# Order of the attention products in a cross-attention layer: key tile 2 right behind tiles 1 and 3

## The edit

In rounds 0 and 2 of MAIN the entry pv2 moves from slot 4 and slot 3 to slot 0, right behind pv13. The other rounds and the other tables stay, and so do the orders of the other engines.

```diff
 MAIN = {
     "TENSOR": [
-        {0: ["z2", "pv13"], 1: ["n0"], 2: ["mT", "n1", "V0", "n2"], 4: ["pv2", "n3", "V1", "n4", "n5", "z3", "n6"],
+        {0: ["z2", "pv13", "pv2"], 1: ["n0"], 2: ["mT", "n1", "V0", "n2"], 4: ["n3", "V1", "n4", "n5", "z3", "n6"],
          5: ["oT"], 6: ["n7"], 7: ["pv0", "n8", "K0"], 8: ["Q0"], 9: ["n9"]},
...
-        {0: ["pv13"], 1: ["n0", "mT", "n1"], 2: ["yT0", "yT1"], 3: ["n2", "n3", "pv2", "n4"], 4: ["h0", "n5"],
+        {0: ["pv13", "pv2"], 1: ["n0", "mT", "n1"], 2: ["yT0", "yT1"], 3: ["n2", "n3", "n4"], 4: ["h0", "n5"],
          5: ["h1", "n6", "h2", "n7"], 7: ["pv0", "n8", "h3"], 8: ["oT"], 9: ["h4", "n9"]},
```

## What the kernel has to compute

```python
q, k, v = query @ Wq + bq, ctx @ Wk + bk, ctx @ Wv + bv      # split into 16 heads
scores = einsum('bhqd,bhkd->bhqk', q, k) / sqrt(16)
scores = where(j < i, scores, -1e30)
attn = softmax(scores, axis=-1); attn[:, :, 0, :] = 0
x = layer_norm(query + einsum('bhqk,bhkd->bhqd', attn, v) @ Wo + bo, ln1_g, ln1_b)
out = layer_norm(x + relu(x @ W1 + b1) @ W2 + b2, ln2_g, ln2_b)
```

## Where the time went without the edit

| | |
|---|---|
| median of 3 runs | 621.98 us (621.7 to 623.51) |
| the profiled execution | 623.92 us, span 622.2 us |
| TensorE matmul (PE) busy | 568.1 us, 91% of the span |
| VectorE (DVE) busy | 457.4 us, 74% |
| ScalarE (ACT) busy | 363.5 us, 58% |
| GpSimd (POOL) busy | 324.9 us, 52% |
| attention products, line 970 | 1024 matmuls, 85.4 us, mean 442 ns |
| chain that ended last | PE 60%, DVE 19%, SPq 8% |

### Its profile

How to read it: one execution, slowest core, us unless ns; L and a number is a source line. 1 busy time by engine, 2 the same in 40 slices (tenths; PEclk the granted TensorE clock), 3 DMA queues, 4 the chain that set the end, 5 groups by cost and what they waited for, 6 DMA issues and landing times.

```text
span 622.2 us, 12291 instructions
## 1 busy us (share of the span) xinstructions
PE 568.1 (91%) x4076; PEld 384.1 (62%) x4076; DVE 457.4 (74%) x1607; ACT 363.5 (58%) x647; POOL 324.9 (52%) x441
## 2 busy tenths in 40 slices
PE   6279979999999999999999999999999999899795
PEld 3116425747775677647765677657765686566675
DVE  2396878886789777986789767977788769833845
ACT  3505746777366854778366844777376834584260
POOL 6643425652494635851494546851494515444753
PEclk8758979999999999999999999999999999989998
DMA  7673474263316513273316413263316312100001
GB/s 264 136 150 53 81 138 82 42 138 52 53 36 140 99 25 82 37 169 51 53 41 166 77 30 67 48 158 52 54 45 118 61 31 58 58 13 1 19 17 35
DMA packets 39007, 47.10 MB, mean 76 GB/s; under 512 B 11168, under 2 KB 22304, under 8 KB 38944
## 3 DMA queue, kind: packets, MB, share of 16 engines
q1 hardware_dynamic: 38944, 46.31, 35.5%
HBM read 16.65 MB, written 4.19 MB: 34 GB/s over the span
## 4 chain that ended last, share of the span: by engine, by line
PE 60%; DVE 19%; SPq 8%; issue 6%; ACT 3%; DMA 2%; POOL 1%; ACTq 0%; POOLq 0%; DVEq 0%
PE scratch L912 36%; PE o_ps L970 7%; PE scores_T L953 7%; SPq L439 7%; PE scores L934 7%; DVE scores L768 6%; PE scratch L977 2%; DVE stat L786 2%; ACT x_T_hi L705 2%; DVE maxima L768 1%; DVE y L800 1%; DVE x_T_lo L822 1%; DVE hid_lo L864 1%; DMA probs<-in_L_xattn_Wq_dram 1%; DVE rest L836 1%
## 5 line engine op out<-in xcount | busy, mean ns | idle before, releaser
L768 DVE CUSTOM_DVE_ANT_0 scores<-scores,mask 128x384 f32<-128x384 f32 (+3 forms) x512 | 239.5, 513 | 61.9 <-PE scores L934 60.5
L666 ACT ACTIVATE probs<-scores_T 128x512 f32<-128x512 f32 x320 | 181.1, 597 | 117.6 <-PE scores_T L953 114.0
L548 POOL TENSOR_SCALAR_AFFINE_SELECT probs<-probs 128x512 f32<-128x512 f32 x128 | 80.7, 642 | 186.1 <-ACT probs L666 186.1
L934 PE MATMUL scores<-qk_stack 96*128 96x384 bf16 (+3 forms) x512 | 124.2, 315 | 17.7 <-DMA qk_stack<-qk_part 11.6
L953 PE MATMUL scores_T<-qk_stack 98*128 98x384 bf16 (+3 forms) x512 | 119.2, 306 | 6.3 <-DMA qk_stack<-shift 4.9
L934 PEld LDWEIGHTS scores<-qk_stack 96*128 96x128 bf16 x512 | 40.1, 99 | 76.8 <-DVE maxima L768 32.7
L970 PE MATMUL o_ps<-probs,v_aug 128*32 128x512 f32 (+3 forms) x1024 | 85.4, 442 | 0.0
L912 PE MATMUL scratch<-w_hi,hid_hi 128*128 128x256 f32 x256 | 75.3, 294 | 1.4 <-ACT hid_hi L705 1.4
L953 PEld LDWEIGHTS scores_T<-qk_stack 98*128 98x128 bf16 x512 | 41.5, 99 | 52.0 <-issue 21.2
L912 PE MATMUL scratch<-w_lo,hid_hi 128*128 128x256 f32 x256 | 72.4, 283 | 0.0
L912 PE MATMUL scratch<-w_hi,hid_lo 128*128 128x256 f32 x256 | 72.2, 282 | 0.0
(11 more groups left out here) (120 smaller groups left out, 1055.8 us busy)
## 6 DMA issues: line engine op xcount, KB each, us to landing
qk_stack<-qk_part SPq DMA_DIRECT2D x384, 64.0 KB, 2.4
c_in<-in_ctx_T_dram SPq DMA_DIRECT2D x8, 512.0 KB, 5.6
x_in<-in_x_T_dram SPq DMA_DIRECT2D x8, 512.0 KB, 4.4
out_dram<-z SPq DMA_DIRECT2D x16, 256.0 KB, 4.1
y<-in_x_dram SPq DMA_DIRECT2D x7, 512.0 KB, 3.6
probs<-in_L_xattn_W_dram SPq DMA_DIRECT2D x1, 1024.0 KB, 9.2
v_aug<-in_L_xattn_W_dram SPq DMA_DIRECT2D x1, 1024.0 KB, 11.0
qk_stack<-shift SPq DMA_DIRECT2D x64, 4.0 KB, 1.7
```

The costliest lines, as they stand in the source:

```text
L548: nc.gpsimd.affine_select(out=part, in_=part, compare_op=ALU.is_gt, fill=0.0, base=0, pattern=[[0, GH], [1, P]], channel_multiplier=-1).th ...
L666: nc.scalar.activation(dst, bank, ACT.Exp, scale=SCALE).then_inc(exp_done, 1)
L768: last = nc.vector.tensor_tensor_reduce(bank[:, at:at + w], bank[:, at:at + w], earlier, 1.0, LOWEST, ALU.add, ALU.max, top[:, h, qt:qt + 1])
L934: last = nc.tensor.matmul(bank[:, at:at + w], q_stack[0:STACK, g, h, P * qt:P * qt + P], k_stack[0:STACK, g, h, 0:w], start=True, stop=True)
```

## Timing with the edit

The kernel needs nearly the same time, 0.2% less.

The changed kernel takes 621.07 us (619.38 to 622.8, 22 runs) against 622.01 us for the kernel before (620.8 to 623.79, 22 runs). The medians differ by 0.9 us. The ratio is 0.998, with a 95% interval of 0.9971 to 0.9988, so between 0.7 and 1.8 us are gained.

The account below looks back on a forecast made before the run. It took TensorE as the limit in round 0 and a chain through VectorE in round 2. Six joins of 0.14 us gave 0.8 us, round 2 gave 0, so from 621.98 us the likeliest was 621.2, range 619.3 to 623.3.

Parts of the forecast that it names:

- the sum of 0.8 us: Round 0: six joins at 0.14 us each were to gain 0.8 us, with 0 counted for round 2.
- the saving per join: Joining pv2 to pv13 was to save 0.14 us each time, a fixed cost of starting a group.
- Six times: Round 0: the saving of 0.14 us was counted in all six middle iterations.
- no new wait in front of pv2: Rounds 0 and 2: the moved pv2 was to find its data ready in all twelve places, so no added wait.
- Nothing from round 2: Round 2: TensorE's 0.51 us wait for VectorE was to just move to the place pv2 leaves; gain counted as 0.
- The way to a slower kernel: Rounds 0 and 2: later first scores idle VectorE and ScalarE 0.44 us twelve times, 627.3 us; over 0.3% slower: 0.15.

## Afterwards

### Why the prediction was right, and where its sum was not

The direction and the size of the time were as forecast: 621.07 us measured against 621.2. That it came so close is partly luck: in the sum of 0.8 us, the saving per join was too small and the number of joins too large. The range of 619.3 to 623.3 was also wide beside a gain of 0.7 to 1.8.

**Main cause.** A group of attention products that stands alone between other products costs TensorE a fixed 0.23 us or so, on top of its streaming: 0.10 ahead of its first matmul and 0.13 in it. Joining pv2 to pv13 drops one such toll. In round 0 TensorE is the limit (before the change its matmuls show no idle time in that round in iterations 2 to 6), and the round shrinks from 19.30 to 19.04 us in five iterations, 1.3 us in all, inside the 0.7 to 1.8 us measured. With round 0 alone changed the ratio was 0.9976 (0.9963 to 0.9989), the whole gain. With pv2 as early but one score product away from pv13, round 0 took 19.28 us; with the two joined but late, 19.08. In these iterations joining is what counts, not the place. The kernel with the two joined but late was not clearly faster as a whole (ratio 0.999, 0.9975 to 1.0005), as its first middle iteration lost 0.22 us to a wait for ScalarE.

**The saving per join, 0.14 us: mis-sized.** The prediction took it from the groups' own rows, from their own starts on. It overlooked the toll ahead of a lone group, which is in the row of the work before it: score products of 1024 columns took 0.53 us ahead of pv2 and 0.43 ahead of other scores. The whole round shrank by 0.26.

**Six times: it was five.** The first middle iteration has no z2 in round 0, because the batch that z2 would finish does not exist yet. There the turn of the moved pv2 comes before its mask is done; the prediction expected no new wait in front of pv2 anywhere. The timeline of TensorE and its weight loads shows it; the kernel after, round 0 of iteration 1:

```profile
95.98 1.76 PE L970 MATMUL o_ps<-probs,v_aug 128*32 128x384 f32 x24
...
97.09 0.16 PEld L970 LDWEIGHTS o_ps<-probs,v_aug 128*32 128x32 f32 x8 [0.32 <-POOL probs L548]
...
97.67 0.39 PE L953 MATMUL scores_T<-qk_stack 98*128 98x512 bf16 x1
...
103.77 0.39 PE L934 MATMUL scores<-qk_stack 96*128 96x384 bf16 x2 [0.75 <-DVE maxima L768]
```

The joined group takes 1.69 us (97.67 - 95.98), 0.25 over the 1.44 elsewhere, as the weights of pv2 wait for GpSimd's mask. That eats up what joining saves: the fifth score unit (n4) starts 6.73 us into the round, as before. The round then waits 0.75 us for VectorE's maxima, also as before, and takes 14.55 us against 14.56. So the step "no new wait in front of pv2" failed in one of the twelve places, and that place gave no gain. With 0.26 for 0.14 and five for six, the sum would have been 1.3 us in place of 0.8.

**Nothing from round 2: right.** VectorE's chain sets that round. TensorE's wait of 0.51 us ahead of the transpose of the maxima went away and came back as 0.64 us ahead of the fifth score unit; the round stayed at 18.17 us. With round 2 alone changed the ratio was 1.0005 (0.9994 to 1.0015).

**The way to a slower kernel did not come about.** Slot 1 of round 0 does start later, by 0.43 us, and VectorE's first maxima with it. By the fourth unit the order is already 0.23 us ahead of the old one, because pv2 no longer stands there; the idle time that VectorE had at that place took up the delay.

**What the toll is.** In the trace it appears only around these products, which the rows give as 128*32. It is paid behind z2 as well as behind scores: z2's last product takes 0.21 us to pv13, where its others take 0.12. Score products run into the 128*128 fp32 transposes without it: 0.22 us for 512 columns, as between themselves. Of the 0.13 us in the group, 0.11 lie at its end: the last four matmuls of pv2 take 0.33 us to the next product, and four of the same form take 0.22 to the next four of their group. The wait for a mask that the program puts ahead of each key tile isn't the toll: in the joined group the first four of pv2 start 0.11 us after the last four of pv13, which themselves started 0.11 us after the four before them (302.42, 302.53 and 302.64). The Trainium skill, page "TensorEngine Tiling (Array Packing)", section "Tiling Modes", says that changing the tiling mode drains TensorE, while going from one tile to another in a mode does not. That agrees with the trace, where four matmuls of a group start within 0.02 us of one another and the 0.10 us ahead and the 0.13 us within are paid once per group. No run here separates the tiling from other traits of these products, so that part stays an inference.

### What to carry to other kernels

Where TensorE is the limit, look for a form of product that costs extra when it stands alone, and put the groups of that form together if their data is ready: here each lone group saved was worth 0.22 to 0.26 us, early in the round or late. Not every change of form costs (next section). Price such a switch with the row of the work before it as well as its own, from start to start. Look at each round by itself first: the same edit gave all its gain in one round, and nothing in another where VectorE set the pace.

### What was not expected

The transpose mT, which the rows give as 128*16, pays no toll: in the kernel after it follows scores of 512 columns at 0.21 us (303.85 - 303.64) and is left after 0.12 (303.97 - 303.85).

```profile
303.64 0.38 PE L953 MATMUL scores_T<-qk_stack 98*128 98x512 bf16 x1
...
303.85 0.27 PE L989 MATMUL scratch<-ident,maxima 128*16 128x128 f32 x1
...
303.97 0.38 PE L934 MATMUL scores<-qk_stack 96*128 96x512 bf16 x1
```

A small stationary tile alone isn't what costs.

Spans of single executions differ by as much as the change gives. In the last full batch TensorE had a mean granted clock of 0.91 in round 2 of the kernel before, which took 18.43 us, and 1.00 in the run with round 0 alone changed, where it took 16.83. In the kernel after the clock was 0.90 there and the round took 17.67. The program of that round is the same in all three. From windows of the traces, in this order:

```profile
537.10:555.50 18.40, 15.61 (x93) 9.74 (x91) 8.58 (x26) 13.66 (x24) 3.68 (x7) 0.91 0.10 30
```

```profile
535.60:552.50 16.90, 14.10 (x94) 8.69 (x93) 8.63 (x27) 13.66 (x24) 3.78 (x7) 1.00 0.10 33
```

```profile
534.93:552.60 17.67, 15.20 (x93) 9.43 (x91) 8.57 (x26) 13.65 (x24) 3.70 (x7) 0.90 0.09 32
```

The columns are the stretch and its length, busy us of PE, PEld, DVE, ACT and POOL, the granted clock, the DMA share and GB/s. The means of 0.91 and 0.90 come from a stretch within the round at half the full clock (a granted clock of 0.50, which is 1.2 GHz of 2.4). In all three traces TensorE had first waited 1.48 us for VectorE; in the run with round 0 alone changed the clock stayed up even so. The lower clock cost 1.6 us in the kernel before and 0.8 in the kernel after, where TensorE would have waited for VectorE during part of that stretch anyway. That is as much as the change gives, which is why the rounds and not the spans were compared.
